# The first 128 targets of three relational layers: edge counts and a dense sum in place of gathered rows

## The diff under test

The 128 targets of tile 0 get no gathers: their number of steps is set to 0. A new stage, `first_counts`, counts their edges by source, relation and target, in 64 groups of two targets, by the same products of masks. It keeps each count as a bf16 value and a bf16 remainder, and stores both as 25 tiles of 128 sources x 8 relations x 128 targets. Wherever a tile of a relational table is made, TensorE multiplies its rows, relation by relation, with that tile's counts, which ScalarE's queue loads, and keeps the sum over all 25 tiles in a bank of its own. The sum is added to tile 0's own part at the end of the stage that made the table. The remainders are used only where a node has 256 or more outgoing edges (`passes` is 2); otherwise `passes` is 1.

```diff
+GP = 2
+NP0 = P // GP
@@ edge_tables
+            dve.wait_ge(s_Tr, 1)
+            nc.vector.tensor_scalar(fine[:, 0, :], g.rows[:, :], 6, ~(2 * REL - 1), ALU.logical_shift_right, ALU.bitwise_and)
+            nc.vector.tensor_scalar(fine[:, 1, :], g.rows[:, :], REL - 1, 1, ALU.bitwise_and, ALU.logical_shift_left)
+            nc.vector.tensor_scalar(fine[:, 2, :], ints[:, 1, :], GP - 1, None, ALU.bitwise_and)
+            v(nc.vector.tensor_scalar(fine[:, 3, :], ints[:, 1, :], 1, None, ALU.logical_shift_right))
+            v(nc.vector.scalar_tensor_tensor(fine16[:, :], fine[:, 0, :], 1.0, fine[:, 1, :], ALU.add, ALU.add))
+            nc.vector.tensor_tensor(g.fine_hi[:, :], fine16[:, :], fine[:, 2, :], ALU.add)
+            nc.vector.tensor_copy(g.fine_group[:, 0:C], fine[:, 3, 0:C])
...
-            for h in range(2):
+            for h in range(3):
...
+            v(nc.vector.memset(steps_t[:, 0:1], 0.0))
@@ first_counts (new stage after adjacency), VectorE, TensorE, ScalarE and the stores
+            with dve.Fori(0, tiles, 1) as t:
+                for k in range(PER):
+                    with dve.Fori(0, count, 1) as j:
...
+                        nc.vector.scalar_tensor_tensor(slot_of(mine, slot)..., g.fine_group[:, bass.ds(c, Q)],
+                                                       g.group_number[...], g.fine_hi[:, bass.ds(c, Q)], ALU.is_equal, ALU.mult)
+                        nc.vector.tensor_tensor(slot_of(low, slot)..., g.lanes[:, :, :], g.key_lo[...], ALU.is_equal)
+                        nc.vector.tensor_tensor(slot_of(high, slot)..., num1[...], slot_of(mine, slot)..., ALU.is_equal)
...
+            def remainder(n, k):
+                nc.tensor.matmul(rem[k % 2][:, 0:W16], g.ident[:, :], full[k % 2][:, :], start=True, stop=False)
+                nc.tensor.matmul(rem[k % 2][:, 0:W16], minus[:, :], whole[:, :, :, bass.ds(pairs, GP)]..., start=False, stop=True)
...
+            def counted(n, k):
+                nc.scalar.copy(full[k % 2][:, :], a)
+                nc.scalar.copy(whole[:, :, :, bass.ds(pairs, GP)], a.rearrange("p (t r d) -> p t r d", r=REL, d=GP))
...
+            def rest(n, k):
+                nc.scalar.copy(below[:, :, :, bass.ds(pairs, GP)], rem[k % 2][:, 0:W16]...)
...
+            act.wait_ge(s_below, NP0 + 4)
+            act.dma_start(g.firsts[:, :, 1, :]..., below[:, :, :, :]...)
...
+            sp.wait_ge(s_whole, NP0)
+            sp.dma_start(g.firsts[:, :, 0, :]..., whole[:, :, :, :]...)
+            sp.wait_ge(s_st, 32)
@@ first_table and gather_sum: where a table tile is made
+                counts_in(act, g, t, cnt[u], s_cnt[u], s_dense)
...
+                first_sum(2 * i, 0)          # first_table: after the next tile's products
...
+                if second:
+                    first_sum(t - 2, u)      # gather_sum: at the end of tile t's gathers
...
+            dve.wait_ge(s_own, T + 1)
+            folded(nc, dve, own, dense, s_dsum, s_fold)
@@ gather_sum: tile 0
-            first, count, before = span_of(dve, g, 0, B)
-            with dve.Fori(0, count, 1) as j:
-                edges(0, first, j, before + j)
...
+                if isinstance(t, int) and t == 0:
...
+                    nc.vector.tensor_copy(res[u][:, :], own_of(0)).then_inc(s_res, 1)
+                    return
@@ new helpers
+def counts_in(act, g, t, to, s_cnt, s_dense):
+
+    act.wait_ge(s_dense, t + 1)
+    act.sem_inc(g.waited, 1)
+    at = t if isinstance(t, int) else act.snap(t)
+    act.dma_start(to[:, :, :], g.firsts[bass.ds(at, 1), :, :, :].rearrange("t p k x -> p (t k) x")).then_inc(s_cnt, 16)
+
+
+def dense_sum(nc, pe, g, t, u, passes, prod, cnt, dense, s_low, s_cnt, s_dense):
+
+    half = t // 2 if isinstance(t, int) else pe.snap((t - u) // 2)
+    pe.wait_ge(s_low, t * (REL // 2) + REL // 2)
+    pe.wait_ge(s_cnt[u], half * 16 + 16)
+    pe.sem_inc(g.waited, 1)
+    with pe.Fori(0, passes, 1) as k:
+        for r in range(REL):
+            to = cnt[u][:, bass.ds(k, 1), r * P:(r + 1) * P].rearrange("p k d -> p (k d)")
+            nc.tensor.matmul(dense[:, :], to, prod[u][:, r, 0:2, :].rearrange("p k d -> p (k d)"), start=False, stop=False)
+            nc.tensor.matmul(dense[:, D:2 * D], to, prod[u][:, r, 2, :], start=False, stop=False)
+    nc.tensor.matmul(dense[:, 0:1], g.zeros[:, 0:P], g.zeros[:, 0:1], start=False, stop=False).then_inc(s_dense, 1)
+
+
+def folded(nc, dve, own, dense, s_dsum, s_fold):
+
+    mine = own[:, 0:1, :].rearrange("p a d -> p (a d)")
+    dve.wait_ge(s_dsum, 1)
+    nc.vector.tensor_tensor(mine, mine, dense[:, 0:D], ALU.add).then_inc(s_fold, 1)
+    dve.wait_ge(s_fold, 1)
+    nc.vector.tensor_tensor(mine, mine, dense[:, D:2 * D], ALU.add)
```

More of the change, by code:

```diff
@@ L153, in edge_tables @@
         tmp = ph.sb("tmp", [H, C])
[L154 to L158, removed]
+        edge0 = ph.sb("edge0", [H, 3, 2])
+        edge0i = ph.sb("edge0i", [H, 3, 2], I32)
+        span = ph.sb("span", [H, 3, 2])
+        flat = ph.sb("flat", [1, 2, 3 * H])
+        work = ph.sb("work", [1, 3, 3 * H])
+        fine = ph.sb("fine", [P, 4, W], I32)
+        fine16 = ph.sb("fine16", [P, W], F16)
         tiles = ph.sb("tiles", [1, 5, T])
@@ L163, in edge_tables @@
         dram_ends = nc.dram_tensor("ends_rows", (2, W), F32).ap()
[L164 to L166 removed]
+        dram_span = nc.dram_tensor("span_rows", (2, 3 * H), F32).ap()
+        s_fill, s_in, s_val, s_end, s_T, s_Tc, s_st, s_row, s_v, s_io, s_sp, s_fl, s_Tr = ph.sems(
+            "fill", "in", "val", "end", "T", "Tc", "st", "row", "v", "io", "sp", "fl", "Tr")
         block = ph.block()
@@ L212, in _ @@
             act.wait_ge(s_T, 4)
-            nc.scalar.copy(g.rows[:, :], psum[2][:, 0:W])
+            nc.scalar.copy(g.rows[:, :], psum[2][:, 0:W]).then_inc(s_Tr, 1)
         @block.vector
@@ L238, in _ @@
             nc.vector.memset(g.key_group[:, C:], -1.0)
-            dve.wait_ge(s_io, 2)
+            dve.wait_ge(s_Tr, 1)
[6 more added lines that the diff above has]
+            nc.vector.tensor_copy(g.fine_group[:, 0:C], fine[:, 3, 0:C])
+            nc.vector.memset(g.fine_group[:, C:], -1.0)
+            dve.wait_ge(s_io, 3)
             nc.vector.tensor_copy(cnum[:, :], cnumi[:, :])
@@ L279, in _ @@
             v(nc.vector.tensor_tensor_scan(total_t, ones[:, 0:T], steps_t, 0.0, ALU.mult, ALU.add))
-            nc.vector.tensor_copy(g.groups[:, :, 0, :], first.rearrange("o (t q) -> o t q", q=PER))
-            nc.vector.tensor_copy(g.groups[:, :, 1, :], count.rearrange("o (t q) -> o t q", q=PER))
+            for k, what in enumerate((first, count)):
+                nc.vector.tensor_copy(g.groups[:, :, k, :], what[:, 0:NG].rearrange("o (t q) -> o t q", q=PER))
+                nc.vector.tensor_copy(g.fine_groups[:, :, k, :], what[:, NG:NG + NP0].rearrange("o (t q) -> o t q", q=PER))
             nc.vector.tensor_copy(g.spans[:, :, 0], first_t)
@@ L506, in _, with first_counts, group, step @@
                     sp.wait_ge(done[u], (T - T // 2, T // 2)[u] * 16)
+def first_counts(nc, g):
+    with Phase(nc, "cnt") as ph:
+        whole = ph.sb("whole", [P, T, REL, P], BF16)
+        below = ph.sb("below", [P, T, REL, P], BF16)
+        low = ph.sb("low", [P, RING, P, Q], F16)
+        high = ph.sb("high", [P, RING, Q // 2, W16, 2], F16)
+        numi = ph.sb("numi", [P, W16, 2], I32)
+        num1 = ph.sb("num1", [P, W16, 2], F16)
+        mine = ph.sb("mine", [P, RING, Q], F16)
+        minus = ph.sb("minus", [P, P], BF16)
+        acc = [ph.ps(f"acc{k}", [P, BANK]) for k in range(4)]
+        rem = [ph.ps(f"rem{k}", [P, BANK]) for k in range(2)]
+        s_io, s_num, s_mine, s_hot, s_used, s_sum, s_whole, s_rem, s_below, s_st = ph.sems(
+            "io", "num", "mine", "hot", "used", "sum", "whole", "rem", "below", "st")
+        full = [ph.sb(f"full{u}", [P, W16]) for u in range(2)]
+        tiles = NP0 // PER
+        block = ph.block()
+        @block.vector
+        def _(dve):
+            dve.wait_ge(s_io, 1)
+            nc.vector.tensor_copy(num1[:, :, :], numi[:, :, :]).then_inc(s_num, 1)
+            nc.vector.tensor_scalar(minus[:, :], g.ident16[:, :], -1.0, None, ALU.mult).then_inc(s_num, 1)
+            dve.wait_ge(s_num, 2)
+            table = [dve.alloc_register(f"fine{k}") for k in range(2 * PER)]
+            done = dve.alloc_register("fine_visits")
+            dve.reg_mov(done, 0)
+            slot_of = lambda a, slot: a[:, bass.ds(slot, 1)]
+            with dve.Fori(0, tiles, 1) as t:
+                dve.reg_load(table, g.fine_groups[0:1, bass.ds(t, 1), :, :].rearrange("o t k q -> o (t k q)"))
+                for k in range(PER):
+                    first, count = group_of(nc, dve, table, k)
+                    with dve.Fori(0, count, 1) as j:
+                        c = step_start(nc, first + j * Q)
+                        v = visits_of(dve, done)
+                        slot = dve.snap(v % RING)
+                        dve.wait_ge(s_used, v + 1)
```

(157 more changed lines are left out.)

5 lines of the change are left out of this document (3 added, 2 removed).

## The program it belongs to

```python
dst = (3125 * uniform(100000) ** 2.0).astype(int32)     # then sorted: low targets have most edges
src = randint(0, 3125); edge_type = randint(0, 8)
seg = edge_type * N_NODES + dst

def _rgcn_layer(x, W, root, bias, src, dst, seg):
    agg = segment_sum(x[src], seg, num_segments=N_REL * N_NODES)
    agg = agg.reshape(N_REL, N_NODES, -1)
    return einsum('rnd,rde->ne', agg, W) + x @ root + bias

h = x
for l in range(2):
    h = relu(_rgcn_layer(h, weights[l], roots[l], biases[l], src, dst, seg))
h = sigmoid(_rgcn_layer(h, weights[2], roots[2], biases[2], src, dst, seg))
```

## The kernel as it stood

| what | value |
|---|---|
| time, median of 3 | 7725.36 us (7724.69 to 7730.1) |
| the profiled execution's own time | 7728.56 us |
| its span in the profile | 7726.5 us |
| PE (TensorE matmul) busy | 4282.9 us, 55% |
| DVE (VectorE) busy | 3992.8 us, 52% |
| POOL (GpSimd) busy | 2614.4 us, 34% |
| ACT (ScalarE) busy | 1704.3 us, 22% |
| indirect transfers of rows, each relational layer | 848 |

### Profiler output for the unedited kernel

The page is one execution under the profiler, slowest core; times in us unless marked ns, Lnnn a source line. Parts: engine busy times, 40 slices in busy tenths (PEclk is TensorE's granted clock), DMA queues, the critical chain, the costliest instruction groups (busy, mean ns, idle before and its releaser), DMA issues. The chain is left out here.

```text
span 7726.5 us, 85117 instructions
## 1 busy us (share of the span) xinstructions
PE 4282.9 (55%) x17609; PEld 2250.6 (29%) x17663; DVE 3992.8 (52%) x6140; ACT 1704.3 (22%) x2531; POOL 2614.4 (34%) x2742
## 2 busy tenths in 40 slices
PE   5876743099924553485556664556654444430583
PEld 2545731034311223442223331223322222220121
DVE  8975739899858962352223331223331111228894
ACT  1561111078722212351011120011110000010352
POOL 0000004000000001005777767777767777730000
PEclk8997866599956777896677786678776666655896
DMA  1575733266525542255566665566665555553443
GB/s 56 172 250 193 255 130 140 68 186 179 162 89 204 221 168 85 72 198 173 165 180 198 208 198 164 164 188 204 199 187 158 159 160 161 162 134 119 132 135 105
DMA packets 515804, 1252.04 MB, mean 162 GB/s; under 512 B 72276, under 2 KB 301834, under 8 KB 495590
## 3 DMA queue, kind: packets, MB, share of 16 engines
q0 software_dynamic: 174992, 568.57, 25.4%
q1 hardware_dynamic: 324866, 593.31, 23.5%
q10 hardware_dynamic: 15876, 89.38, 3.0%
HBM read 989.44 MB, written 261.55 MB: 162 GB/s over the span
## 5 line engine op out<-in xcount | busy, mean ns | idle before, releaser
L2321 POOL DMA_INDIRECT rel1s_rows<-rel_table,rel1s_at x848 | 814.4, 960 | 308.6 <-issue 220.8
L2321 POOL DMA_INDIRECT rel0s_rows<-rel_table,rel0s_at x848 | 812.6, 958 | 282.8 <-issue 221.4
L2321 POOL DMA_INDIRECT rel2s_rows<-rel_table,rel2s_at x848 | 802.3, 946 | 290.1 <-issue 210.5
L2416 PE MATMUL rel2s_acc<-rel2s_rows,rel2s_hot 128*128 x847 | 468.1, 563 | 549.2 <-SPq L2309 523.9
L2416 PE MATMUL rel1s_acc<-rel1s_rows,rel1s_hot 128*128 x823 | 395.6, 494 | 436.0 <-SPq L2309 420.4
L2416 PE MATMUL rel0s_acc<-rel0s_rows,rel0s_hot 128*128 x823 | 398.5, 497 | 428.8 <-SPq L2309 418.6
L1455 PE MATMUL gatx_acc<-gatx_w,gatx_feat 128*65 128x400 f32 x1600 | 540.6, 500 | 32.6 <-DVE gatx_w L1357 32.6
L1729 POOL DMA_INDIRECT mixa_y<-y_sorted,g_rank x25 | 23.7, 950 | 1565.1 <-PEq L75 1557.8
L1915 PE MATMUL mamb_acc<-mamb_st,g_ident 128*128 128x512 f32 (+1 forms) x448 | 250.2, 724 | 214.9 <-DVE mamb_st L1906 214.9
L1212 DVE CUSTOM_DVE_ANT_0 gatm_junk<-gatm_srow,gatm_gone 128x3200 bf16<-128x3200 f32 x100 | 343.2, 3489 | 43.1 <-DMA gatm_gone<-absent 38.6
L1357 DVE SCALAR_TENSOR_TENSOR gatx_w<-gatx_w,gatx_adj 128x1600 f32<-128x1600 f32 x200 | 363.2, 1817 | 0.5 <-ACT gatx_w L1407 0.5
(11 more groups left out here) (526 smaller groups left out, 8620.6 us busy)
## 6 DMA issues: line engine op xcount, KB each, us to landing
mamb_bc<-dbc SPq DMA_DIRECT2D x64, 1600.0 KB, 6.6
agg_strip<-strips SPq DMA_DIRECT2D x100, 800.0 KB, 5.9
gatx_adj<-adj SPq DMA_DIRECT2D x200, 400.0 KB, 3.1
adj<-adj_counts SPq DMA_DIRECT2D x25, 1600.0 KB, 7.1
latx_adj<-adj SPq DMA_DIRECT2D x100, 400.0 KB, 3.0
rel_table<-rel0p_prod POOLq DMA_DIRECT2D x25, 1536.0 KB, 5.3
rel_table<-rel0s_prod ACTq DMA_DIRECT2D x25, 1536.0 KB, 6.3
rel_table<-rel1s_prod ACTq DMA_DIRECT2D x25, 1536.0 KB, 6.3
```

Source lines behind the costliest of these rows:

```text
L2321: pool.indirect_dma_start(rows[:, u, k, :], None, table, bass.IndirectOffsetOnAxis(ap=at[:, n:n + 1], axis=0)).then_inc(s_in[u], 16)
L2416: nc.tensor.matmul(acc[a][:, :], to, row[:, 0:2 * D], start=fresh and k == 0, stop=False)
```

## Forecast, written ahead of the run

GpSimd's issue of indirect transfers was taken to pace the gather stages. From 7725 us, -595 + 135 + 57 + 15 + 75 + 45 = -268 us gave 7457 us, range 7390 to 7540.

## Measured

Run time went down by 3.9%.

| | before | after |
|---|---|---|
| time, median of 8 | 7725.71 us (7719.5 to 7732.42) | 7426.9 us (7425.32 to 7433.84) |
| span of the profiled execution | 7726.5 us | 7422.7 us |

The ratio of after to before is 0.9614, with a 95% interval of 0.9604 to 0.9625: 299 us faster. The prediction was 7457 us, with a range of 7390 to 7540.

A forecast was written before the change was run, and what follows sets the result against it.

The forecast's parts named there:

- gathers gone: Relational gather stages: 160 of 848 gathers come off each of three layers whole, at 1.24 us each, 595 us less.
- counting: New counting stage: about 80 visits at about 1.7 us, two masks built on VectorE plus the selection, 135 us more.
- store of the counts: After the counting: 13.1 MB stored at the 230 GB/s of the adjacency's drain, nothing under it, about 57 us more.
- third pass over the edge tables and finer keys: Third pass over the edge tables and finer keys: about 15 us more, an estimate.
- dense sum in the first table: First table, TensorE full: 16 matmuls a tile, 2.6 us on all 25 tiles, 65 us, with small waits 75.
- late tiles and ends of the two gather stages that make a table: Two table-making gather layers: dense sum shows on late tiles and at the tail, 20 to 25 us each, 45 in all.
- The pace of the gathers: Each relational layer's gather stage is paced by GpSimd's issue of indirect transfers, 48 or 49 in 60 us, 1.24 us each.
- small waits: Making of the first table: they raise the dense sum's cost from 65 to 75 us.
- the load term: Loads of counts, 0.5 MB a tile: they fit beside 200 GB/s, with no time added in the sum.
- The way to slower: Dense sum at 7.6 us a tile exposed on all 75 tiles, two counting visits a group: 7987 us; slower 0.04.

## Review

### Why the prediction was right

**The main cause.** The kernel is 299 us faster because 480 gathers are gone, 160 in each of three stages that GpSimd paces at 1.25 us a gather. With the gathers of the first 128 targets taken off and nothing put in their place, the three stages took 598 us less than before (about 592 by the medians of whole runs). What replaces them costs 299 us in the profile; that the gain is 299 us too is chance. The rest of the program came out 4.5 us shorter, which no run was made to explain; it took 898 to 903 us in all the runs with the gathers gone. This is how the forecast terms came out:

| term | forecast, us | measured, us |
|---|---|---|
| gathers gone | -595 | -598 |
| counting | +135 | +151 |
| store of the counts (measured: with the stage's start and end) | +57 | +40 |
| third pass over the edge tables and finer keys, for the counting | +15 | +12.5 |
| dense sum in the first table | +75 | +61 |
| late tiles and ends of the two gather stages that make a table | +45 | +34 |
| the rest | 0 | -4.5 |
| sum | -268 | -304 |

The measured column is of the profiled spans, 7726.5 and 7422.7 us. The 191 us of the counting stage are the difference in the first table's start between the changed kernel and the one without that stage; 151 us of them lie between its first large mask and the last store's issue. The 34 us are what the changed kernel's three gather stages take above the same kernel without counts. They and the 598 us can be off by some 10 us, as the four times of that run lay 20 us apart. The forecast total missed the measured times by 31 us, and no one term by more than 17; but two of the terms are near their mark by luck, as told below. The 15 us of keys were an estimate without a row behind it; the run without counts showed 12.5.

**The pace of the gathers: right.** The prediction took GpSimd's issue as the bound because 48 or 49 gathers fit into 60 us whatever TensorE did. With each gathered row cut from 1536 to 512 bytes, the DMA share fell from 0.57 to 0.21 and the last gather stage did not get shorter; it took 880 us instead of 859. Nor did VectorE or TensorE hold that stage: the profile puts some of GpSimd's gaps there down to VectorE's row numbers, but these are 0.3 us long at most, like the gaps in which it waits for nothing. The Trainium skill, page "DMA: Bandwidth & Descriptors", section "SWDGE vs HWDGE vs iDMA", says that a GpSimd core computes the descriptors of such transfers in software; this case's trace fits that, with 0.95 us of GpSimd busy for each gather of 128 rows and 0.30 us between two.

**The dense sum: right in size where TensorE is full.** In the making of the first table TensorE is busy 30 of 30 us, and the 16 products add 2.6 us a tile, as the forecast had from pairs of products 0.33 us apart (0.32 in the row that it read). The 10 us of small waits that it put on top did not come.

**The late tiles: the right size for a wrong reason.** The prediction put 45 us on the two gather stages that make a table, because TensorE's dense products would show on late tiles (the last ones of a stage, where each tile has few edges and table rows are made at the highest rate), and nothing on the loads of counts, 0.5 MB a tile, which would fit beside 200 GB/s. It is the other way round, and the size was luck. With the products left out and the loads kept, the two stages took 938 us each, against 940 and 935 with both; TensorE's granted clock on late tiles fell from 0.88 to 0.79 of full speed at that, so the products are not priced alone, but their going gave nothing back. With the products kept and the loads cut to a sixteenth the stages took 925 and 923 us; with half the bytes 931 and 924. The step that failed is judging a transfer by the mean rate: the load term, put at nothing, was worth 26 us of the 34.

What the loads change in the waits is GpSimd's wait for VectorE's copy of the row numbers: 33.9 us with the loads and 18.1 us with small ones, over 280 us of late tiles. With the loads whole and each gathered row cut to 512 bytes the wait was 20.3 us over the same window, and the two stages were 21 us shorter from their first to their last gather. So the loads cost most of this time only beside full rows, which speaks for the two kinds of transfer getting in each other's way; the granted clock was a little higher in that run, too, at 0.93 against 0.89. In the code VectorE copies the next row numbers of a step's place only when the rows gathered there before have landed, and in order with its work on the table. That rows land later beside a load fits this but is not shown: the profile's median from issue to landing of a gather is 3.1 us with full and with small loads. The Trainium skill, page "DMA: Bandwidth & Descriptors", section "Issuing engines are not separate DMA queues", says that transfers of all issuers run on the same 16 DMA engines and interleave. That would account for it, but no run here shows the interleaving.

**The counting stage: the right total from two errors.** The sum of counting and store, forecast at 192 us, came out at 191, by luck. The forecast had VectorE's masks as the bound, 1.7 us for each of about 80 visits. There were 77, but most groups have one visit, and for each group TensorE also makes the remainder, by f32 products over 400 columns. TensorE was busy 19.73 of 20 us at full clock, and the counting took 151 us. Without the remainders VectorE became the full engine, with 18.56 of 20 us, and the counting took 122 us. The step that failed is pricing the stage by the two masks that it shares with the adjacency, without adding up TensorE's new work for a group. Against this the stores ran faster than the 230 GB/s taken from the adjacency's drain: 13.1 MB, issued at 722 and 724 us, had landed by 756 us. The 230 GB/s were the mean of a window in which the DMA engines were busy only 0.66 of the time; inside it stood a stretch at a share of 1.00 and 362 GB/s.

**The way to slower** supposed every dense product to cost its full duration on all 75 tiles. Durations of pipelined products overlap: 0.38 and 0.27 us for a pair that starts 0.32 us after the last. In 50 of the 75 tiles, those of the gather stages, leaving them out gave nothing back.

### What to carry to other kernels

Where one engine issues at a fixed pace through a stage, count its instructions: what is taken away comes off whole, and cutting bytes there gains nothing (where other large transfers ran beside the gathers, it did gain some). A replacement is priced by its full bill, every engine's work per group and every transfer, because the engine that bounds it need not be the one that bounded the stage it was copied from. A rate read from a window counts only with the share of time in which the DMA engines were busy in it, and a run that takes work off TensorE is read together with its granted clock. Work that a run never reads is paid for all the same: leaving out the remainders of the counts, which only nodes with 256 or more outgoing edges would need, and with them half the bytes of every load, made the changed kernel a further 0.8% faster (ratio to before 0.9535 against 0.9614), at the price of being right only for graphs without such nodes.

### What the runs showed of the hardware

- A gather of 128 rows took GpSimd 1.25 us from start to start with 1536 bytes a row, where nothing else held it. With 512 bytes a row it was not faster: most took 0.94 us and 0.30 us between, but some 1.07 us or more, and the mean rose from 945 to 976 ns. Why is open.
- Loads of counts beside the gathers, 0.5 MB a tile, cost two gather stages 26 us more at full size than at a sixteenth, though the mean DMA share on late tiles was only 0.67. With gathered rows of 512 bytes instead of 1536 and full loads, 21 us were gone as well.
- With 16 bf16 products a tile left out, TensorE's mean granted clock over the late tiles fell from 0.88 to 0.79, and its products of mask and rows took longer (the larger one 445 instead of 409 ns).
- The two stores of counts, 13.1 MB from SBUF, moved at 407 GB/s while both were under way. The adjacency's drain moved 230 GB/s as a mean over 40 us, and 362 in the 10 us of them with the highest DMA share. Two windows (start:end, length, busy of TensorE, its weight load, VectorE, ScalarE and GpSimd, PEclk, DMA share, GB/s), of the drain in the kernel before and of the stores in the changed kernel; the second share reads slightly above 1:

```profile
570.00:580.00 10.00, 0.83 (x25) 0.74 (x25) 9.25 (x6) 0.00 (x0) 0.00 (x0) 0.50 1.00 362
```

```profile
724.00:754.00 30.00, 0.00 (x0) 0.00 (x0) 0.00 (x0) 0.30 (x1) 0.00 (x0) 0.57 1.05 407
```
